# Two attention stages as one program per engine, a one-pass fp32 rotation, and the first attention units placed between the last q projections

## What was changed

- The bodies of the two blocks become functions, and one block runs the cross-attention's and then the self-attention's program on each engine. What the barrier ordered is now ordered by semaphores (`wkv_lo`, `wq_lo`, `fed`). The clearing of semaphores and the barrier now stand between the self-attention and the feed-forward part.
- The rotation is one matmul of fp32 operands (the biased tile and the constant itself). The fp32r copies of the rotation and of the biased tile, ScalarE's second bias and GpSimd's subtraction are gone.
- The units of the first two token tiles alternate, so that unit 0 to 3 need only the q tiles of the first eight heads. Units 0 to 2 are scored, and units 0 and 1 turned, between the projections of the last q tiles, in banks of PSUM that are free there.
- GpSimd adds the output bias of three token tiles ahead of the q tiles, and starts on Wo only when all q tiles are split.

The core of the diff, with lines that only change their indentation left out:

```diff
-        cross(nc, m, d, sem, s)
-
-        lasting = s.ln1.signals() + [s.blanked]
+        attention_stages(nc, m, d, sem, s)
+
+        lasting = s.ln2.signals() + [s.blanked] + s.pieces.signals()
         nc.clear_and_free_semaphores([x for x in made if x not in lasting])
         nc.all_engine_barrier()
         made[:] = lasting
-        self_attention(nc, m, d, sem, s)
         feed_forward(nc, m, d, sem, s, out, stored)
...
+def attention_stages(nc, m, d, sem, s):
+    cross_sync, cross_gpsimd, cross_tensor, cross_scalar, cross_vector = cross(nc, m, d, sem, s)
+    self_sync, self_gpsimd, self_tensor, self_scalar, self_vector = self_attention(nc, m, d, sem, s)
+    with nc.Block() as block:
...
+        @block.tensor
+        def _(pe):
+            cross_tensor(pe)
+            self_tensor(pe)
...
-    units = [(t, h, n) for t in range(NT) for n in [4 if t < 2 else 2] for h in range(0, HEADS, n)]
+    units = [(t, h, 4) for h in range(0, HEADS, 4) for t in range(2)] + [(t, h, 2) for t in range(2, NT) for h in range(0, HEADS, 2)]
...
+    EARLY = 3
+    def score_bank(u):
+        return 0 if u < EARLY else u % 2 * 2
+    def value_bank(u):
+        return 7 if u < 2 else 6 + u % 2
+    def rot_bank(j):
+        return ROT_BANK + j % 2 if j < 6 else ROT_BANK
...
# GpSimd
+        for t in range(NT - 1):
+            pool.wait_ge(s.ln1.h, t + 1)
+            pool.tensor_tensor(m.x[:, t, :], m.x[:, t, :], m.bo[:, :], ALU.add).then_inc(xb, 1)
         for j in range(len(tiles)):
-            pool.wait_ge(biased_hi, j + 1)
-            if j >= 2:
-                pool.wait_ge(rotated, j - 1)
-            pool.tensor_tensor(m.qbl[j % 2][:, :], m.qb[j % 2][:, :], m.qbh[j % 2][:, :].bitcast(F32),
-                               ALU.subtract).then_inc(biased_lo, 1)
+            pool.wait_ge(biased, j + 1)
             if j >= 2:
                 pool.wait_ge(split_done, j - 1)
             pool.tensor_tensor(m.qc[j % 2][:, :], m.qb[j % 2][:, :], m.const(C_COS, N), ALU.mult).then_inc(cosed, 1)
...
         pool.wait_ge(wo_loaded, 16)
+        pool.wait_ge(split_done, len(tiles))
...
# TensorE
         def rotate(j):
-            pe.wait_ge(biased_lo, j + 1)
-            if j >= 2:
+            pe.wait_ge(biased, j + 1)
+            if j >= 7:
+                pe.wait_ge(sined, j)
+            elif j >= 2:
                 pe.wait_ge(sined, j - 1)
-            else:
-                pe.wait_ge(rot_made, 1)
-            pe.matmul(ps[:, ROT_BANK + j % 2, :], m.rot[:, :], m.qbh[j % 2][:, :], start=True, stop=False)
-            pe.matmul(ps[:, ROT_BANK + j % 2, :], m.rot[:, :], m.qbl[j % 2][:, :], start=False, stop=True).then_inc(rotated, 1)
+            pe.matmul(ps[:, rot_bank(j), :], m.const(C_ROT, P), m.qb[j % 2][:, :], start=True, stop=True).then_inc(rotated, 1)
...
             project(j, slice(0 if j >= 2 else N // 2, N)).then_inc(projected, 1)
+            if j == 8:
+                turn(0)
+                score(1)
+            if j == 9:
+                value(0)
             if j:
                 rotate(j - 1)
+            if j == 6:
+                score(0)
+            if j == 9:
+                turn(1)
+                score(2)
             if 1 <= j <= NT:
...
-            if j == len(tiles) - 2:
-                score(0)
-        score(1)
         rotate(len(tiles) - 1)
+        score(3)
+        value(1)
...
# ScalarE
-            act.activation(m.qbh[j % 2][:, :], ps[:, PROJ_BANK + j % 2, :], ACT.Identity, bias=m.wT[:, col:col + 1],
-                           scale=scale).then_inc(biased_hi, 1)
...
-        for j in range(len(tiles)):
+        for j in range(8):
             bias(j)
+            if j == 7:
+                exps(0)
             if j:
                 split_hi(j - 1)
-        exps(0)
-        split_hi(len(tiles) - 1)
-        exps(1)
+        bias(8)
+        move0(0)
+        exps(1)
+        split_hi(7)
+        bias(9)
+        move0(1)
+        exps(2)
+        split_hi(8)
+        split_hi(9)
+        exps(3)
...
# VectorE, behind the tiles 0 to 6 (maxes(0) stands in tile 5)
+        move1(0)
+        invert(0)
         maxes(1)
-        split_lo(len(tiles) - 1)
+        rotary(7)
+        split_lo(6)
+        rotary(8)
+        move1(1)
+        maxes(2)
+        split_lo(7)
+        invert(1)
+        output(0)
+        rotary(9)
+        split_lo(8)
+        maxes(3)
+        split_lo(9)
```

More of the change, by code:

```diff
@@ new lines, in tensor_program, with score, turn_max, spread_max @@
+    def tensor_program(pe):
+        def score(n):
+            pe.wait_ge(ct_lo, n + 1)
+            if n % GROUP == 2 and n > GROUP:
+                pe.wait_ge(m_reduced, n // GROUP)
+            elif n % GROUP == 1 and n > GROUP:
+                pe.wait_ge(kept, n)
+            elif n >= 2:
+                pe.wait_ge(kept, n - 1)
+            bank = score_bank(n)
+            hi, lo = ctT(m.cth, n), ctT(m.ctl, n)
+            for c in range(DC):
+                if n == 0:
+                    pe.wait_ge(g_lo, c + 1)
+                pe.matmul(ps[:, bank, :], hi[:, c, :], m.gh[:, c, :], start=c == 0, stop=False)
+                pe.matmul(ps[:, bank, :], lo[:, c, :], m.gh[:, c, :], start=False, stop=False)
+                last = pe.matmul(ps[:, bank, :], hi[:, c, :], m.gl[:, c, :], start=False, stop=c == DC - 1)
+            last.then_inc(scored, 1)
+        def turn_max(b):
+            pe.wait_ge(kept, GROUP * (b + 1))
+            for t in range(NT):
+                last = pe.transpose(ps[:, turn_bank(b), t * P:(t + 1) * P], m.part[b % 2][:, t * P:(t + 1) * P], ident)
+            last.then_inc(m_turned, 1)
+        def spread_max(b):
+            pe.wait_ge(m_col, b + 1)
+            if b:
+                pe.wait_ge(lowered, GROUP * b)
+                pe.wait_ge(m_all, b)
+            for t in range(NT):
+                last = pe.matmul(ps[:, MAX_BANK, t * P:(t + 1) * P], m.tmax[:, b % 2, t:t + 1].to_broadcast([P, P]),
+                                 ident, start=True, stop=True)
+            last.then_inc(m_spread, 1)
+        def spread_logit():
+            pe.wait_ge(t_logit, 1)
+            pe.wait_ge(m_reduced, GROUPS)
+            for t in range(NT):
+                last = pe.matmul(ps[:, TOKEN_BANK, t * P:(t + 1) * P], m.mcol[:, t:t + 1].to_broadcast([P, P]),
+                                 ident, start=True, stop=True)
+            last.then_inc(t_all, 1)
+        def attend(k):
+            b = k // GROUP
+            pe.wait_ge(p_hi, k + 1)
+            pe.wait_ge(p_lo, k + 1)
+            pe.wait_ge(cn_lo, k + 1)
+            hi, lo = m.cnh[k // 2 % SLOTS][:, k % 2, :], m.cnl[k // 2 % SLOTS][:, k % 2, :]
+            ph, pl = m.ph[k % 3][:, :], m.pl[k % 3][:, :]
+            first, end = k % GROUP == 0, k % GROUP == GROUP - 1
+            for c in range(DC):
+                if k == 0:
+                    pe.wait_ge(hT_made, c + 1)
+                elif first:
+                    pe.wait_ge(o_added, DC * (b - 1) + c + 1)
+                own = slice(c * P, (c + 1) * P)
+                pe.matmul(ps[:, c, :], hi[:, own], ph, start=first, stop=False)
+                pe.matmul(ps[:, c, :], lo[:, own], ph, start=False, stop=False)
+                pe.matmul(ps[:, c, :], hi[:, own], pl, start=False, stop=end).then_inc(attended, 1)
+        def feed(t, c, lhs, rhs, start, stop):
+            tok = slice(t * P, (t + 1) * P)
+            return product(pe, ps[:, out_bank[t], :], (lhs[0][:, c, tok], lhs[1][:, c, tok]),
+                           (rhs[0][:, c, :], rhs[1][:, c, :]), start, stop)
+        pe.wait_ge(head_loaded, 16)
+        for t in range(NT):
+            pe.wait_ge(ln0.h, t + 1)
+            for c in range(DC):
+                last = pe.transpose(ps[:, c, t * P:(t + 1) * P], m.h[:, t, c * P:(c + 1) * P], ident)
+            last.then_inc(h_turned, 1)
+        for n in range(STEPS):
+            if n < TILES:
+                score(n)
+            if n % GROUP == 0 and n:
+                if n // GROUP <= GROUPS:
+                    turn_max(n // GROUP - 1)
+            if n % GROUP == 1 and n > GROUP:
+                if n // GROUP <= GROUPS:
+                    spread_max(n // GROUP - 1)
+            if n == LAST + 3:
+                spread_logit()
+            if n >= ATTEND:
+                attend(n - ATTEND)
+        pe.wait_ge(acced, TILES)
+        pe.wait_ge(tot_made, GROUPS - 1)
+        pe.wait_ge(lowered, TILES)
+        pe.wait_ge(consts_loaded, 16)
+        pe.matmul(ps[:, DEN_BANK, :], m.const(C_ONES, P), m.tot[:, :], start=True, stop=False)
+        pe.matmul(ps[:, DEN_BANK, :], m.const(C_ONES, P), m.acc[(GROUPS - 1) % 2][:, :], start=False, stop=True).then_inc(den_sum, 1)
+        pe.wait_ge(enc_lo, DC)
+        pe.wait_ge(w1_lo, DC)
+        for t in range(NT):
+            if out_bank[t] == DEN_BANK:
+                pe.wait_ge(rden, 1)
+            for c in range(DC):
+                feed(t, c, (m.hTh, m.hTl), (m.w1h, m.w1l), c == 0, False)
+        for c in range(DC):
```

(243 more changed lines are left out.)

1291 lines of the change are left out of this document (507 added, 784 removed).

## The program it belongs to

```python
q = _rotary((x @ Wq + bq).reshape(b, s, 16, 64))
k = _rotary((x @ Wk + bk).reshape(b, s, 4, 64))
v = (x @ Wv + bv).reshape(b, s, 4, 64)
logits = jnp.einsum('bqhgd,bkhd->bhgqk', qg, k) * scale      # four query heads share one k, v head
w = jax.nn.softmax(jnp.where(causal, logits, -1e30), axis=-1)
out = jnp.einsum('bhgqk,bkhd->bqhgd', w, v).reshape(b, s, 1024)
return out @ Wo + bo

x = x + xattn(_layernorm(x), ctx); x = x + attn(_layernorm(x)); x = x + ffn(_layernorm(x))
```

## Baseline

| what | value |
|---|---|
| time, median of 3 runs | 808.32 us (806.18 to 808.62) |
| the profiled execution: its time, its span | 810.63 us, 808.9 us |
| TensorE (PE) busy | 765.6 us, 95% |
| VectorE (DVE) busy | 508.7 us, 63% |
| ScalarE (ACT) busy | 427.4 us, 53% |
| GpSimd (POOL) busy | 339.7 us, 42% |

### Its profile

The page is one execution under the profiler, slowest core; times in us unless marked ns, Lnnn a source line. Parts: engine busy times, 40 slices in busy tenths (PEclk is TensorE's granted clock), DMA queues, the critical chain, the costliest instruction groups (busy, mean ns, idle before and its releaser), DMA issues. The chain is left out here.

```text
span 808.9 us, 10529 instructions
## 1 busy us (share of the span) xinstructions
PE 765.6 (95%) x3766; PEld 639.8 (79%) x3766; DVE 508.7 (63%) x717; ACT 427.4 (53%) x712; POOL 339.7 (42%) x261
## 2 busy tenths in 40 slices
PE   4999999999999999999987849999999999999988
PEld 3887888888888888777866649998878888888866
DVE  5324444554446445897857998873633797999942
ACT  4445545555555554865535546663221587788830
POOL 2466444465446643798207689907002000000002
PEclk9999999999999999999999959999999999999989
DMA  8552332233332211652020050002005699999913
GB/s 324 159 156 79 105 98 85 79 105 105 104 95 88 81 51 53 237 180 105 1 105 0 3 206 2 1 1 105 1 1 178 250 350 393 366 381 372 376 74 117
DMA packets 25763, 112.64 MB, mean 139 GB/s; under 512 B 3440, under 2 KB 4720, under 8 KB 18288
## 3 DMA queue, kind: packets, MB, share of 16 engines
q1 hardware_dynamic: 23888, 105.69, 37.2%
q0 software_dynamic: 1824, 6.29, 2.3%
HBM read 105.68 MB, written 6.29 MB: 138 GB/s over the span
## 5 line engine op out<-in xcount | busy, mean ns | idle before, releaser
L762 DVE TENSOR_TENSOR partial_max<-partial_max,banks 128x512 f32<-128x512 f32 x60 | 41.2, 687 | 147.0 <-PE banks L465 147.0
L690 POOL TENSOR_TENSOR ctxT_lo<-ctxT,ctxT_hi 128x512 fp32r<-128x512 f32 x64 | 82.9, 1295 | 89.3 <-ACT ctxT_hi L572 89.2
L1003 DVE TENSOR_TENSOR piece_lo<-piece,piece_hi 128x2048 fp32r<-128x2048 f32 x48 | 108.9, 2288 | 12.8 <-ACT piece_hi L993 12.2
L690 POOL TENSOR_TENSOR ctx_lo<-ctx,ctx_hi 128x512 fp32r<-128x512 f32 x64 | 84.5, 1320 | 74.6 <-ACT ctx_hi L576 74.4
L993 ACT ACTIVATE piece_hi<-piece 128x2048 fp32r<-128x2048 f32 x48 | 91.9, 1919 | 24.2 <-DMA piece<-in_pieces 23.9
L463 PE MATMUL banks<-g_hi,ctxT_hi 128*128 128x512 f32 x256 | 100.9, 394 | 3.5 <-DVE g_lo L845 2.5
L508 PE MATMUL banks<-probsT_hi,ctx_hi 128*128 128x512 f32 x256 | 100.8, 394 | 0.6 <-issue 0.4
L464 PE MATMUL banks<-g_hi,ctxT_lo 128*128 128x512 f32 x256 | 100.4, 392 | 0.0
L465 PE MATMUL banks<-g_lo,ctxT_hi 128*128 128x512 f32 x256 | 100.4, 392 | 0.0
L510 PE MATMUL banks<-probsT_lo,ctx_hi 128*128 128x512 f32 x256 | 99.7, 389 | 0.0
L509 PE MATMUL banks<-probsT_hi,ctx_lo 128*128 128x512 f32 x256 | 99.6, 389 | 0.0
(11 more groups left out here) (249 smaller groups left out, 1804.7 us busy)
## 6 DMA issues: line engine op xcount, KB each, us to landing
piece<-in_pieces SPq DMA_DIRECT2D x54, 1024.0 KB, 7.2
ctxT<-in_ctxT SPq DMA_DIRECT2D x32, 512.0 KB, 3.6
ctx<-in_ctx SPq DMA_DIRECT2D x32, 512.0 KB, 3.3
w_qv<-in_W_qv SPq DMA_DIRECT2D x4, 1024.0 KB, 5.6
sorted_rows<-blank SPq DMA_DIRECT2D x8, 256.0 KB, 4.5
w_q<-in_Wq SPq DMA_DIRECT2D x1, 2048.0 KB, 7.7
w_o<-in_Wo SPq DMA_DIRECT2D x1, 2048.0 KB, 8.3
sorted_tokens<-sorted_rows POOLq DMA_DIRECT2D x2, 1024.0 KB, 7.3
```

The costliest lines, as they stand in the source:

```text
L690: return pool.tensor_tensor(out, raw, hi.bitcast(F32), ALU.subtract)
L762: dve.tensor_tensor(part, part, ps[:, score_bank(n), :], ALU.max).then_inc(maxed, 1)
L1003: eng.tensor_tensor(lo[:, :, :], raw[:, :, :], hi[:, :, :].bitcast(F32), ALU.subtract).then_inc(self.lo_made[n % self.SLOTS], 1)
```

## Measured

Run time went down by 1.6%.

The changed kernel takes 794.29 us, median of 4 runs (793.63 to 795.83), against 807.25 us for the kernel before, measured beside it. The ratio is 0.984, with a 95% interval of 0.9824 to 0.9856. The profiled execution took 794.72 us with a span of 792.9 us.

The account below looks back on a forecast made before the run. TensorE becomes the limit once VectorE is freed: 45 us plus 4 for rotations plus 9 idle makes 58 instead of 67. Savings 9 + 3.7 - 1.5, about 11 us, give 797 us, 790 to 803 in 8 of 10.

Parts of the forecast that it names:

- the 0.69 us that the forecast set against 1364 and 1022 ns: From last cross projection to first attention units: VectorE's sum and low part take about 0.69 us when GpSimd is silent.
- VectorE loses 14 us of excess and TensorE becomes the limit: Last cross projection to first attention units: about 6.7 us off sums, 5.3 off q splits, some 2 off k's; VectorE needs some 40.
- An fp32 rotation costs 0.86 us against 0.46, so ten cost 4 us more of TensorE: In the q projections: ten rotations add 4 us to TensorE's about 45 at full clock, making 49.
- 9 us of idle are left for the pipeline and the interleaved tail, so that 67 us become 58: TensorE's restart to steady attention pace: 9 us idle for pipeline filling and rotation, sine, maximum and exponential waiting in turn; 9 saved.
- the point that the forecast had used: End of the forecast's stretch: TensorE's steady attention pace at about 488 us, counted from its restart at 421.2.
- The restart behind the norm comes 3.7 us sooner: At the boundary: the barrier's 2.1 us go and the fourth norm tile's chain runs under the half projections; about 3.7 us.
- The moved barrier costs 1.5 us at the feed-forward part: At the feed-forward part: the barrier moved there costs about 1.5 us more than the join there.
- the subtraction and the late Wo in one term: On VectorE: with GpSimd's subtraction gone and Wo put off, nearly all excess goes, about 6.7, 5.3 and some 2 us.
- The in-order tail and the moved barrier as the way to lose, with 811 us: Tail stalls TensorE on fp32 rotations and early units; moved barrier with lower clock eats the rest; about 811 us, slower 0.04.

## Review

### Why the prediction was right

The forecast was 797 us from 790 to 803, 11 us faster; the kernel came to 794.3, 13 us faster. The mechanism held: VectorE had been held up by GpSimd, and TensorE became the limit once it was not. The idle time left over was put too high, and there is some luck in how close the sum came: the projections gave 3.5 us more than forecast, and the entry of the feed-forward part cost 1.7 us more in the profiled execution.

**The main cause.** In the stretch of the q projections, VectorE's sums and splits, which read two operands from SBUF, had been waiting inside the instruction for GpSimd operations that were running when they started. Before the change these took 1364 and 1022 ns on average, after it 767 and 686, with the same shapes and counts. In the traces of both kernels and of all six experiments, every sum and split between 420 and 485 us that is longer than 0.72 us (16 before, 2 after) started under a GpSimd operation and ended 0.55 us after that operation did, as here in the kernel before, where the GpSimd operation is a bias addition:

```profile
437.49 1.29 POOL L1086 TENSOR_TENSOR x_res<-x_res,b_o_all 128x512 f32<-128x512 f32 x1
437.56 1.76 DVE L1331 TENSOR_TENSOR q_cos<-q_cos,q_sin 128x512 f32<-128x512 f32 x1 [0.15 <-POOL q_cos L1082]
```

Where GpSimd is silent the same operations are short. In the kernel before, a pair of splits took 1.39 us, 0.69 for one, in the 2.05 us that GpSimd sat idle ahead of its 461.62:

```profile
460.15 1.39 DVE L1342 TENSOR_TENSOR q_hi_lo<-q_cos,q_hi_lo 64x512 fp32r<-64x512 f32 x2
...
461.62 1.09 POOL L1082 TENSOR_TENSOR q_cos<-q_biased,consts 128x512 f32<-128x512 f32 x1 [2.05 <-DVE q_hi_lo L1342]
```

The pairs at 451.50 and 468.79 took 1.39 as well, again with GpSimd idle, and so did the changed kernel's. The two sums of the kernel before that started between two GpSimd operations, at 454.09 and 462.75, took 0.69 us each. In the changed kernel a sum had GpSimd silent from its start to its end:

```profile
450.73 0.69 DVE L1357 TENSOR_TENSOR q_cos<-q_cos,q_sin 128x512 f32<-128x512 f32 x1
...
452.98 1.09 POOL L1090 TENSOR_TENSOR q_cos<-q_biased,consts 128x512 f32<-128x512 f32 x1 [3.18 <-DVE q_hi_lo L1368]
```

These are the 0.69 us that the forecast set against 1364 and 1022 ns. So the time that VectorE lost can be put down to single operations: of 14.3 us before, 8.3 were lost to the subtraction, 3.3 to Wo and 2.7 to bias additions; after the change 0.8 are left. What this was worth to the kernel was measured in part. With only the one wait removed that holds GpSimd's work on Wo back until the last split, the kernel took 798.5 us, 4.2 more. With the old rotation and its GpSimd subtraction put back, it took 798.6 us, 4.3 more. With a GpSimd operation of the subtraction's size added that nobody waits for, VectorE lost as much as with the old rotation (6.9 us in either trace) and the kernel took 2.8 us more, with an interval that just touches the change's. The rotation's other 1.5 us are not explained by a run: with it put back TensorE also waited 3.1 us for the subtraction's result, and, by an estimate from 0.85 against 0.46 us for each of ten tiles, it had some 4 us less of rotation to do. The bias additions were moved in every run, so their share of the 13 us is not shown.

VectorE's operations with an operand in PSUM did not take longer. In the kernel before, eight sine products and mask additions of 128x512 lay wholly beside a working GpSimd and took 0.68 to 0.70 us, as this sine product did:

```profile
448.57 1.10 POOL L1082 TENSOR_TENSOR q_cos<-q_biased,consts 128x512 f32<-128x512 f32 x1 [1.33 <-PE banks L1106]
...
448.87 0.68 DVE L1328 TENSOR_TENSOR q_sin<-banks,consts 128x512 f32<-128x512 f32 x1
```

With GpSimd silent, a sine product took 0.69 us (426.60 in the changed kernel) and a mask's addition 0.70 (467.58). A sum, with both operands in SBUF, took 1.75 us beside GpSimd and 0.69 alone.

Point by point:

- *VectorE loses 14 us of excess and TensorE becomes the limit.* Right. The sums fell by 6.0 us in all (ten times 1364 less 767 ns), the q splits by 5.4 and k's low parts by 2.2, together 13.6. From 425.5 to 447 us TensorE is now busy all of the time.
- *An fp32 rotation costs 0.86 us against 0.46, so ten cost 4 us more of TensorE.* Right. In the kernel before, two fp32 products start 0.86 us apart (376.33 and 377.19 us), and a rotation's two matmuls and the one behind them start at 447.91, 448.14 and 448.37, so the two take 0.46. In the changed kernel the pass takes 0.85 us. It starts at 425.54 us, and the second matmul behind it starts at 426.51, which is 0.97 us with the 0.12 of the first matmul in it (the third starts 0.12 behind the second, at 426.63).
- *9 us of idle are left for the pipeline and the interleaved tail, so that 67 us become 58.* This term was mis-sized. TensorE waited 5.8 us there, 3.5 and 2.0 of them in the tail and 0.3 at its end, and it was busy for 29.47 of the 29.5 us between 417.5 and 447 us. From the restart to the same instruction in both kernels, the first score of unit 8 (in the kernel before some 10 us behind the point that the forecast had used), the stage fell by 12.5 us and not by 9, and 0.9 us came behind it.
- *The restart behind the norm comes 3.7 us sooner.* Right: 3.77.
- *The moved barrier costs 1.5 us at the feed-forward part.* Nearly right in the wait, 1.7 us (2.02 instead of 0.32). The profiled execution lost 1.5 us more there, since TensorE ran at half clock for part of the projections behind the wait (granted clock 0.79 from 569 to 577 us, and 0.50 from 571 to 573; they took 7.3 us instead of 5.8). That came in two of the six profiled executions that had this wait.
- *What it did not separate.* It put the subtraction and the late Wo in one term, and did not name the bias additions. Wo turned out as large as the rotation, though it concerns only the last sum and two pairs of splits: they are the links in front of an exponential that TensorE waits for. When GpSimd started on Wo as soon as its last cosine product was done, that wait was 5.8 us instead of 3.5, and the granted clock from 467 to 482 us was 0.66 instead of 0.89.
- *The in-order tail and the moved barrier as the way to lose, with 811 us.* The tail's wait is there, 5.5 us, but the same wait stood there without the early units, too: with the units behind the projections again TensorE waited 4.1 and 1.4 us for the first exponentials, and the kernel took 797.4 us, 3.1 more.

Undone one at a time, the parts cost 4.3 us for the rotation, 4.2 for the late Wo, 3.1 for the early units and 1.4 for the joined programs. That this comes to 13.0 does not show that they add up, since the bias additions have no number in it. The intervals of these runs reach about 0.2% (1.6 us) either way, so the order among the first three is not settled, and that of the early units just touches the change's. The 1.4 is within the noise of the medians, and rests on the trace: 3.4 us gained at one boundary, 1.7 lost at the other.

### What to carry to other kernels

Ahead of a stretch like this one, in which VectorE's sums and splits had two SBUF operands, look at what GpSimd does at the same time, and compare the mean of one operation with its length where GpSimd is silent (here 1364 ns against 0.69 us for the sum): the difference times the count is VectorE time that can be won back without doing less work. It is worth as much to the kernel only where another engine waits for VectorE: here 13.6 us of VectorE time went into a gain of 13 us in which the early units and the boundary have a share. Work of GpSimd that is not urgent, such as preparing a later weight, is best made to wait until VectorE's last urgent operation is through; one wait was worth as much here (4.2 us) as a rewritten rotation (4.3). Moving the barrier paid only the difference between its two places, 3.4 us against 1.7.

### What was not expected of the hardware

- VectorE's sums and splits and GpSimd's operations took turns, one whole operation at a time. A sum that starts 0.07 us behind a GpSimd operation of 1.28 us takes 1.75 us, one that starts 0.32 us behind takes 1.53, one that starts 0.97 us behind 0.90, and each ends about 0.55 us after GpSimd's operation; alone it takes 0.69.
- It cost both engines. Where GpSimd worked on Wo beside VectorE's last sum and splits, its eight operations took 10.27 us instead of 8.02: the five that started under one of those instructions took 1.48 us, the other three 1.03. A pair of VectorE's splits went from 1.39 to 2.86 us.
- The same wait of 2.02 us ahead of the feed-forward part was followed by half clock in two profiled executions (granted 0.50 from 571 to 573 us in the changed kernel, and from 572 to 574.5 with the old rotation) and by full clock, 1.00, in four. From the first matmul behind the wait to the gate product it took 9.1 us instead of 7.6, so a single execution can lose 1.5 us there or not.
